# Moving half of the q-row gathers of a graph-attention layer from the v projection to the k projection

**Profiler page.** The page is one execution under the profiler, slowest core; times in us unless marked ns, Lnnn a source line. Parts: engine busy times, 40 slices in busy tenths (PEclk is TensorE's granted clock), DMA queues, the critical chain, the costliest instruction groups (busy, mean ns, idle before and its releaser), DMA issues. The chain is left out here.

```text
span 3948.0 us, 58271 instructions
## 1 busy us (share of the span) xinstructions
PE 2922.4 (74%) x12770; PEld 2233.9 (57%) x12770; DVE 2041.9 (52%) x4156; ACT 1488.2 (38%) x2297; POOL 1633.3 (41%) x1341
## 2 busy tenths in 40 slices
PE   3636665577698997884897597989978839966933
PEld 2324554355476775663786555767756628854533
DVE  3637666465221223555564685432235556645978
ACT  3623321477343332332332622333423313335265
POOL 2337754111000445773785061004457728841611
PEclk8755676688799998997999798999989969987955
DMA  7845542677223224774444853223257734457567
GB/s 205 264 154 106 97 88 41 165 218 208 79 92 96 81 91 142 217 209 114 117 130 109 203 172 97 91 86 93 91 160 217 213 94 127 130 133 183 182 200 218
DMA packets 328993, 563.93 MB, mean 143 GB/s; under 512 B 164241, under 2 KB 175894, under 8 KB 311366
## 3 DMA queue, kind: packets, MB, share of 16 engines
q1 hardware_dynamic: 144728, 392.10, 33.7%
q0 software_dynamic: 183488, 165.52, 17.5%
q10 hardware_dynamic: 650, 5.00, 0.4%
HBM read 294.00 MB, written 282.70 MB: 146 GB/s over the span
## 5 line engine op out<-in xcount | busy, mean ns | idle before, releaser
L1544 PE MATMUL psP<-w_high,x_high 128*125 128x512 f32 x1920 | 779.5, 406 | 203.5 <-PEq L1540 201.4
L1544 PE MATMUL psP<-w_high,x_low 128*125 128x512 f32 x1920 | 767.4, 400 | 0.0
L1544 PE MATMUL psP<-w_low,x_high 128*125 128x512 f32 x1920 | 765.5, 399 | 0.0
L1496 DVE TENSOR_TENSOR x_low<-xT,x_high 128x1000 fp32r<-128x1000 f32 (+1 forms) x320 | 300.6, 940 | 737.6 <-DVEq L1494 737.5
L1454 ACT ACTIVATE row<-psP 125x512 f32<-125x512 f32 x480 | 287.4, 599 | 813.3 <-ACTq L1453 813.3
L1544 PEld LDWEIGHTS psP<-w_high,x_high 128*125 128x125 f32 x1920 | 361.8, 188 | 347.9 <-issue 263.2
L1488 POOL TENSOR_TENSOR row<-row,bias_row 125x512 f32<-125x512 f32 x160 | 206.7, 1292 | 784.8 <-POOLq L1487 784.8
L1544 PEld LDWEIGHTS psP<-w_high,x_low 128*125 128x125 f32 x1920 | 361.4, 188 | 92.9
L1544 PEld LDWEIGHTS psP<-w_low,x_high 128*125 128x125 f32 x1920 | 362.4, 189 | 85.2
L1444 ACT ACTIVATE x_high<-xT 128x1000 fp32r (+3 forms) x320 | 266.0, 833 | 162.1 <-ACTq L1439 136.4
L1736 POOL DMA_INDIRECT v_rows<-v,src_i x160 | 211.7, 1323 | 174.6 <-issue 154.8
(11 more groups left out here) (301 smaller groups left out, 5246.6 us busy)
## 6 DMA issues: line engine op xcount, KB each, us to landing
k<-row SPq DMA_DIRECT2D x160, 224.0 KB
q<-row SPq DMA_DIRECT2D x160, 224.0 KB
v<-row SPq DMA_DIRECT2D x160, 224.0 KB
attn_rows<-agg SPq DMA_DIRECT2D x40, 896.0 KB
x_rows<-x_rows SPq DMA_DIRECT2D x80, 448.0 KB
agg_l<-xT SPq DMA_DIRECT2D x40, 448.0 KB
agg<-xT SPq DMA_DIRECT2D x20, 896.0 KB
xin_d<-in_x SPq DMA_DIRECT2D x40, 448.0 KB
```

Source lines behind the costliest of these rows:

```text
L1496: nc.vector.tensor_tensor(x_low[:, b], xs, x_high[:, b], ALU.subtract).then_inc(s["split_ready"], 1)
L1544: last = nc.tensor.matmul(psP[k % 4][0:PARTS], x[:, b, c, j * PARTS:(j + 1) * PARTS], w[:, c], start=n == 0, stop=n == len(parts) - 1)
```

**Timings so far.**

| what | value |
|---|---|
| time, median of 3 runs | 3953.28 us (3948.8 to 3969.81) |
| time of the profiled execution | 3949.77 us |
| its span, first to last instruction | 3948.0 us |
| PE busy | 2922.4 us (74%) |
| DVE busy | 2041.9 us (52%) |
| POOL busy | 1633.3 us (41%) |
| ACT busy | 1488.2 us (38%) |
| granted TensorE clock, mean | 0.847 |

**Task.**

```python
def layer(x, l):                       # x: 10000 x 512, D = 512, H = 8 heads of DH = 64
    q = ((x @ Wq[l].T + bq[l]) * scaling).reshape(n, H, DH)
    k = (x @ Wk[l].T).reshape(n, H, DH)
    v = (x @ Wv[l].T).reshape(n, H, DH)
    scores = jnp.einsum('ehd,ehd->eh', q[tgt], k[srcidx])     # per edge: row of q times row of k
    m = jax.ops.segment_max(scores, tgt, num_segments=n)
    p = jnp.exp(scores - m[tgt])
    s = jax.ops.segment_sum(p, tgt, num_segments=n)
    w = p / (s[tgt] + 1e-16)
    agg = jax.ops.segment_sum(w[:, :, None] * v[srcidx], tgt, num_segments=n)
    attn = agg.reshape(n, D) @ Wo[l].T + bo[l]
    ...                                # batch norm, feed-forward, batch norm
```

**Modification.** The projections run in the order q, k, v. In the k stage POOL, which had nothing to do there, gathers the q rows of every odd tile of edges (40 of 80) into a buffer of three, and SP stores them, in edge order, to a new DRAM table `q_of_edge`; each such store stands in SP's stream behind the row store of an odd tile. In the v stage POOL gathers k rows for every tile and q rows only for tiles with odd t (whose index column is t+1); the q rows of even t are loaded by SP with plain transfers from `q_of_edge`. The first two are loaded at the start of the stage; after that the load for tile t+3 stands in SP's stream behind the row store of odd tile t and waits until DVE has reduced tile t. The k stage's index column `2u+1` is the target of edge tile `t = 2u`. The DVE and SP streams of the v stage are written out tile by tile instead of as loops, and in layer 1 the normalisation of xT that ran in the k stage runs in the q stage, now the first.

```diff
@@ project
+    if table is T.k:
+        q_rows = sb("q_on_way", [PARTS, 3, D])
+        q_came = [chip.counted(f"q_came_{b}", len(range(b, TILES // 2, 3)) * 16) for b in range(3)]
+        q_stored = [chip.sem(f"q_stored_{b}") for b in range(3)]
...
+            def store(t):
+                sp.wait_ge(row_ready[t % 2], 1)
+                sp.sem_inc(row_ready[t % 2], -1)
+                rows_dma(sp, table_t[:, t], row[:, t % 2], row_out[t % 2])
+
+            def store_q(u):
+                b = u % 3
+                sp.wait_ge(q_came[b][0], q_came[b][1] + (u // 3 + 1) * 16)
+                sp.sem_inc(chip.kept_sem("seen"), 1)
+                rows_dma(sp, T.q_of_edge[u], q_rows[:, b], q_stored[b])
+
+            if scores is not None:
+                load_q(sp, 0)
+                load_q(sp, 2)
+                for t in range(TILES):
+                    store(t)
+                    if t % 2 == 1 and t + 3 < TILES:
+                        load_q(sp, t + 3)
+            elif table is T.k:
+                for t in range(TILES):
+                    store(t)
+                    if t % 2 == 1:
+                        store_q(t // 2)
+            else:
...
         @block.gpsimd
         def _(pool):
+            if table is T.k:
+                for u in range(TILES // 2):
+                    b = u % 3
+                    if u >= 3:
+                        pool.wait_ge(q_stored[b], ROWS_DMA)
+                        pool.sem_inc(q_stored[b], -ROWS_DMA)
+                    nc.gpsimd.indirect_dma_start(out=q_rows[:, b], out_offset=None, in_=T.q[:, :],
+                                                 in_offset=bass.IndirectOffsetOnAxis(ap=T.dst_ext[:, 2 * u + 1:2 * u + 2], axis=0),
+                                                 bounds_check=N - 1).then_inc(q_came[b][0], 16)
...
@@ scores_and_softmax
-            for rows, table, index in ((q, T.q, T.dst_ext[:, t + 1:t + 2]), (k, T.k, T.src_i[:, t:t + 1])):
+            for rows, table, index in ((k, T.k, T.src_i[:, t:t + 1]), (q, T.q, T.dst_ext[:, t + 1:t + 2]))[0:1 + t % 2]:
                 nc.gpsimd.indirect_dma_start(out=rows[:, b], out_offset=None, in_=table[:, :],
                                              in_offset=bass.IndirectOffsetOnAxis(ap=index, axis=0),
                                              bounds_check=N - 1).then_inc(came[b], 16)
...
-    def on_vector_tile(dve, t, b, earlier):
-
-        dve.wait_ge(came[b], earlier * 32 + (before[b] + 32))
+    def load_q(sp, t):
+        if t >= SLOTS:
+            sp.wait_ge(q_free, 1)
+            sp.sem_inc(q_free, -1)
+        rows_dma(sp, q[:, t % SLOTS], T.q_of_edge[t // 2], q_in[t % SLOTS])
+
+    def on_vector_tile(dve, t):
+        b = t % SLOTS
+        if t % 2 == 0:
+            dve.wait_ge(q_in[b], ROWS_DMA)
+            dve.sem_inc(q_in[b], -ROWS_DMA)
+        dve.wait_ge(came[b], before[b] + gathered(b, t + 1))
...
         dve.sem_inc(free, 1)
+        if t % 2 == 1 and t + SLOTS < TILES:
+            dve.sem_inc(q_free, 1)
...
@@ program
+        T.q_of_edge = scratch("q_of_edge", [TILES // 2, PARTS, D])
...
-            for weight, bias, table, scores in ((A.wk, None, T.k, None), (A.wq, A.bq, T.q, None),
+            for weight, bias, table, scores in ((A.wq, A.bq, T.q, None), (A.wk, None, T.k, None),
                                                 (A.wv, None, T.v, scores_and_softmax)):
...
-                            normalise=layer > 0 and table is T.k)
+                            normalise=layer > 0 and table is T.q)
```

More of the change, by code:

```diff
@@ L1415, in project @@
     if scores is not None:
-        on_pool, on_vector_tile, on_vector_end, on_tensor_end, on_scalar_end = scores(chip, sb, ps, T)
+        on_pool, on_vector_tile, on_vector_end, on_tensor_end, on_scalar_end, load_q = scores(chip, sb, ps, T)
     with nc.Block() as block:
@@ L1423, in _ @@
                 sp.sem_inc(row_out[b], ROWS_DMA)
[L1424 to L1428, removed]
+            def store(t):
[20 more added lines that the diff above has]
+            else:
+                with sp.Fori(0, TILES // 2) as i:
+                    for b in range(2):
+                        sp.wait_ge(row_ready[b], 1)
+                        sp.sem_inc(row_ready[b], -1)
+                        rows_dma(sp, table_t[:, ds(i * 2 + b, 1)].rearrange("p a d -> p (a d)"), row[:, b], row_out[b])
             for b in range(2):
@@ L1480, in _ @@
         def _(pool):
+            if table is T.k:
[7 more added lines that the diff above has]
+                                                 bounds_check=N - 1).then_inc(q_came[b][0], 16)
+                for b in range(3):
+                    pool.wait_ge(q_stored[b], ROWS_DMA)
+                    pool.sem_inc(q_stored[b], -ROWS_DMA)
             if scores is not None:
@@ L1518, in _ @@
             else:
[L1520 to L1527, removed]
+                for t in range(TILES):
+                    split(t, t % 2)
+                    on_vector_tile(dve, t)
                 on_vector_end(dve)
@@ L1567, in scores_and_softmax, with gathered @@
     done = chip.sem("dve_done")
-    came, before = zip(*(chip.counted(f"qk_in_{b}", len(range(b, TILES, SLOTS)) * 32) for b in range(SLOTS)))
-    free, seen = chip.sem("qk_free"), chip.kept_sem("seen")
+    def gathered(b, tiles):
+        return sum(32 if t % 2 else 16 for t in range(b, tiles, SLOTS))
+    came, before = zip(*(chip.counted(f"qk_in_{b}", gathered(b, TILES)) for b in range(SLOTS)))
+    q_in = [chip.sem(f"q_in_{b}") for b in range(SLOTS)]
+    free, q_free, seen = chip.sem("qk_free"), chip.sem("q_free"), chip.kept_sem("seen")
     cols_ready, psS_ready, rows_ready, psC_ready = (chip.sem(n) for n in ("cols_ready", "psS_ready", "rows_ready", "psC_ready"))
@@ L1591, in on_vector_tile @@
         dve.sem_inc(done, -1)
-        nc.vector.tensor_reduce(score[:, :, ds(t, 1)].rearrange("p h a -> p (h a)"),
+        nc.vector.tensor_reduce(score[:, :, t],
                                 q[:, b].rearrange("p (h d) -> p h d", h=HEADS), AXIS.X, ALU.add).then_inc(done, 1)
@@ L1683, in on_scalar_end @@
         nc.scalar.activation(score[:], score[:], ACT.Exp).then_inc(chip.sem("exp_ready"), 1)
-    return on_pool, on_vector_tile, on_vector_end, on_tensor_end, on_scalar_end
+    return on_pool, on_vector_tile, on_vector_end, on_tensor_end, on_scalar_end, load_q
 def aggregate_and_project(chip, sb, ps, T, weight):
```

**Forecast.** POOL's 160 gathers at 1.85 us were taken to bound each v stage. At 260 us the v stages save 36 + 38 us, minus 6 us for the k stages: 68 us, or 3885 us, range 3850 to 3930 us.

**After the run.** About level: a run takes 0.36% less time than it did.

The changed kernel takes 3942.34 us (median of 11 runs, 3931.65 to 3955.34) where the kernel before takes 3955.43 us (11 runs): a ratio of 0.9964, 95% interval 0.9948 to 0.998. It is faster by 13 us, a fifth of the 68 us that were forecast, and lies above the range; what came is the case to which the prediction gave a chance of 0.11, within half a per cent.

What follows compares the result with a forecast made beforehand.

Steps and rivals of the forecast that it cites:

- the 68 us that were forecast: Whole kernel: 36 + 38 us saved in the v stages, minus 6 us for the k stages, giving 3885 us.
- the case to which the prediction gave a chance of 0.11: Whole kernel: time within half a per cent of the kernel before; 0.84 was given to faster, 0.05 to slower.
- 160 gathers at 1.85 us each are almost the whole stage, so 120 need 222 us.: v stage, POOL: gathers fill nearly all of 296 us; with 40 taken out, about 222 us, less than PE's 242 us.
- A plain load is issued only one tile before VectorE wants it.: v stage: loads issued after a row store make DVE wait and delay splits, one reason for 260 us instead of 242 us.
- The rival named in the prediction: Late plain loads stall DVE every second tile: v stages near 296 us, k stages 12 us longer, 3977 us; slower had 0.05.
- 3 us were charged: k stage: takes the 40 moved gathers while POOL is idle, costing 3 us a layer for draining the last q rows.
- PE becomes the limit at 242 us, and the stage comes to 260 us.: v stage: PE and the chain of eviction and splits become the limit; 242 us not fully reached, estimate 260 us.
- DMA work hardly falls.: v stage: a plain load still moves a tile, so DMA share goes from 0.74 of 296 us to nearly 0.85 of 260 us.

**Why the prediction was wrong.**

The main cause: in the changed kernel the v stage is held by two waiting loops of nearly the same length, and not by the number of gathers that GpSimd starts. One is the turn of a slot, from the reduction that frees it over the gathers into it to its next reduction: 11.0 us for an odd tile with three slots, and with the even tile that follows 13.6 us for four tiles. The other runs from a plain load of already gathered q rows, issued by SyncE behind a row store, over the product, the next split, the matmuls and the eviction to the store and the load four tiles later: 14.4 us. A fourth slot alone left the v stages of the two layers at 290.7 and 286.8 us, earlier loads alone left them at 290.2 and 291.2 us, and both together brought them to 268.7 and 264.1 us and the kernel from 3942 to 3897 us, with every gather and every byte as in the change.

- "160 gathers at 1.85 us each are almost the whole stage, so 120 need 222 us." This is the step that failed. The 1.85 us were the length of the stage divided by its gathers, and held waits for slots in them, and in layer 0 13.8 us before the first gather. After 40 gathers were gone, GpSimd's busy time in layer 0 fell by 48 us and the stages by 8.5 and 5.7 us; the rest became idle time, and the named wait for a free slot rose from 24.8 to 74.8 us. The other test agrees: a fourth slot in the kernel before, with all 160 gathers, gave 25 us. That the profile named only 24.8 us as a wait for slots misled: in that same kernel 49 of 77 tiles in layer 0 had their first gather start within 1.2 us of the reduction that freed their slot, and so were held by it, but the profile puts more than half of these gaps down to issue. The 1.85 us were not all wrong: with four slots in the kernel before, GpSimd started one gather right behind the other at about 1.7 us each, so the count of gathers was the next limit, 9 to 20 us below the slots.
- Taking one gather from every second tile hardly shortened the turns: in layer 0 their median fell from 11.0 to 10.8 us for odd tiles and from 10.5 to 10.2 us for even ones. Odd tiles still start two gathers one after the other into one slot, and the second one's rows are what VectorE waits for, 44.0 us in a stage. VectorE takes the tiles in order, so an even tile whose rows are there still waits for the odd one ahead of it.
- "A plain load is issued only one tile before VectorE wants it." This was seen and priced far too low, as part of 18 us. With four slots it was the whole limit: VectorE waited 67.9 us for 38 loads, each multiplied a median of 6.0 us after its issue. The rival named in the prediction, loads that come late on every second tile and keep the v stages near 296 us, is therefore half of what happened; its other half, 12 us more in each k stage, was not: the two stages ahead of v grew by 1.5 us a layer, where 3 us were charged.
- The two loops are told apart by where VectorE waits. From one reduction to the next product took a median of 1.04 us at odd and 2.83 us at even tiles with four slots alone, and 2.36 us at odd and 1.04 us at even tiles with earlier loads alone (layer 0): only the loop that was left holds. In the changed kernel it was 2.29 and 1.53 us, so both do.
- "PE becomes the limit at 242 us, and the stage comes to 260 us." That comes near with both loops cut: 264 and 269 us, with TensorE busy 237.6 of 265 us. The moved gathers then pay, too: the kernel takes 1.4% less than the kernel before, where the kernel before with four slots takes 0.6% less.
- "DMA work hardly falls." Right, the share was 0.75 after, 0.74 before, but it was no ceiling, since the same bytes later moved at 0.82 to 0.84. The traffic matters in a second way. Without the plain loads, still with three slots, the v stages took 269.8 and 274.0 us, 20 and 17 us less than with the loads merely issued earlier. Gathered q rows in layer 0 then landed after a median of 6.0 us, against 6.8 us with the early loads, k rows after 5.4 against 6.0 us. One such landing lies in each four tiles: 20 x 0.8 = 16 us of those 20 us by an estimate from the medians. That the slot loop passes the loads' traffic on in this way is argued, not shown by a run of its own.
- The change also writes the streams of VectorE and SyncE out tile by tile. That alone, in the kernel before, took 3946.79 us against 3951.93 us, a ratio of 0.9992 (0.998 to 1.0004), so how much of the 13 us came from the 40 gathers stays open.

The Trainium skill, in "Perfetto Trace Analysis", section "Optimization Strategy", says that the same gap repeating on the engine that should be saturated can mean too few buffers for the next tile. The trace agrees for one of the two loops: GpSimd's gap before the first gather of a tile, ending 1.13 us after a reduction in 62 of 77 tiles, is the slot loop, but a fourth slot alone hardly shortened the stage.

**What to carry to other kernels.**

Before work is taken off an engine because it looks full, divide its stage into busy time, fixed gaps and waits for buffers, and follow one buffer from free to free: its turn divided by the number of buffers is a pace that no smaller amount of work improves unless the turn gets shorter. Where the profile does not name the wait, compare the start of the work with the end of what frees the buffer: the same short distance again and again shows that it was waited for. When a transfer is moved to another queue, ask what its issue stands behind, and whether that in turn waits for what the transfer delivers; two loops of the same length hide one another, and each looks innocent when it alone is cut. A fourth buffer is a cheap test of which kind of limit it is.

**What the runs showed of the hardware.**

A gather of 125 rows of 2 KB landed medians of 5.0 to 6.9 us after its start on GpSimd, in five profiles of the changed kernel and of variants of both, with the DMA engines 0.69 to 0.77 busy; GpSimd itself was busy for 1.3 to 1.5 us of that in the mean. A second gather started 0.30 us after the end of the first, and one that was held by its slot 1.13 to 1.15 us after the end of VectorE's reduction. A plain load of the same 250 KB was multiplied a median of 6.0 us after its issue, in the 38 cases where VectorE waited for it. The Trainium skill, in "DMA: Bandwidth & Descriptors", section "Anatomy of one DMA — SWDGE (gpsimd) path", has a fit of 2.0 us and the bytes at 436 GB/s for one DMA, which an estimate by that page would make 2.6 us for these 256,000 bytes. The trace does not agree for the gathers under this load: the measured landings are about twice as long or more, and they are the longest part of the slot's turn.
